# The first part of a two-layer kernel rebuilt: division by logarithm and Newton step, paired slot rounds, the shared expert in pieces

**Profiler page.** One profiled execution on the slowest core, in us unless ns is written; L12 is line 12 of the kernel. 1 busy time (PEld: TensorE's weight loads), 2 busy tenths in 40 slices (PEclk: granted clock), 3 DMA queues, 4 the chain that ended last, 5 costly groups with the idle time before them and its releaser, 6 DMA issues.

```text
span 1312.9 us, 16207 instructions
## 1 busy us (share of the span) xinstructions
PE 1129.1 (86%) x5233; PEld 725.3 (55%) x5233; DVE 751.9 (57%) x1030; ACT 502.5 (38%) x884; POOL 405.3 (31%) x293
## 2 busy tenths in 40 slices
PE   0299989873999998997778569999999999999997
PEld 0243434331444444443334258888888888888886
DVE  7889898984665565455555443345334543554332
ACT  2254544531433433343333343344334533453331
POOL 5624343411765776566665500000000000000000
PEclk9999999996999999998988869999999999999999
DMA  5691211112999999999999952222522162224220
GB/s 172 231 340 33 77 55 49 60 68 80 365 371 366 359 370 355 361 360 362 355 360 368 320 176 97 96 97 79 210 96 85 68 246 98 89 73 153 96 72 32
DMA packets 66272, 252.73 MB, mean 192 GB/s; under 512 B 8081, under 2 KB 16529, under 8 KB 57297
## 3 DMA queue, kind: packets, MB, share of 16 engines
q1 hardware_dynamic: 54448, 234.26, 49.2%
q0 software_dynamic: 11776, 17.83, 6.1%
HBM read 229.52 MB, written 27.00 MB: 195 GB/s over the span
## 4 chain that ended last, share of the span: by engine, by line
PE 52%; DMA 17%; issue 2%; ACT 2%; DVE 2%; POOL 1%; SPq 0%; DVEq 0%; POOLq 0%; ACTq 0%
PE bank L1240 27%; PE bank L1253 12%; DMA gu_raw<-in_moe_gu 7%; DMA side_sb<-in_side_u 7%; PE bank L1136 6%; PE bank L1183 3%; PE bank L1162 3%; DMA acc_odd<-y_e,sidx_now 2%; DMA acc_even<-y_e,sidx_now 1%; PE bank L1044 1%; PE bank L1147 1%; ACT L605 1%; ACT gu_raw L611 1%; DMA wkv_tmp<-acc_odd 1%; DVE slot_key L812 0%
## 5 line engine op out<-in xcount | busy, mean ns | idle before, releaser
L1136 PE MATMUL bank<-gu_raw,xs 128*64 128x352 f32 x1024 | 183.3, 505 | 40.2 <-DMA gu_raw<-in_moe_gu 39.2
L1240 PE MATMUL bank<-x1f_hi,dn_hi 128*128 128x512 f32 x512 | 201.0, 393 | 5.9 <-DVE x1f_lo L983 3.2
L1240 PE MATMUL bank<-x1f_lo,dn_hi 128*128 128x512 f32 x512 | 200.0, 391 | 0.0
L1240 PE MATMUL bank<-x1f_hi,dn_lo 128*128 128x512 f32 x512 | 200.0, 391 | 0.0
L957 DVE TENSOR_TENSOR gu_raw<-gu_raw,bank 128x512 f32<-128x512 f32 x64 | 44.0, 687 | 214.8 <-ACT gu_raw L628 214.8
L1136 PEld LDWEIGHTS bank<-gu_raw,xs 128*64 128x64 f32 x1024 | 75.7, 146 | 139.6 <-issue 109.2
L628 ACT ACTIVATE gu_raw<-bank 128x512 f32<-128x512 f32 x64 | 38.3, 599 | 263.3 <-PE bank L1240 263.3
L1098 PE MATMUL bank<-x,sgu 128*128 128x512 f32 x264 | 116.6, 598 | 4.8 <-DVE h_sh L800 4.8
L1240 PEld LDWEIGHTS bank<-x1f_hi,dn_hi 128*128 128x128 f32 x512 | 96.6, 189 | 28.7 <-ACT gu_raw L611 5.2
L748 DVE RECIPROCAL wkv_tmp<-wkv_tmp 128x512 f32<-128x512 f32 x32 | 107.3, 3353 | 1.1
L1240 PEld LDWEIGHTS bank<-x1f_hi,dn_lo 128*128 128x128 f32 x512 | 96.6, 189 | 20.3
(11 more groups left out here) (130 smaller groups left out, 1881.5 us busy)
## 6 DMA issues: line engine op xcount, KB each, us to landing
gu_raw<-in_moe_gu SPq DMA_DIRECT2D x64, 1408.0 KB, 21.7
dn_raw<-in_ffn_w SPq DMA_DIRECT2D x64, 768.0 KB, 4.3
dn_raw<-in_moe_down SPq DMA_DIRECT2D x64, 512.0 KB, 21.9
dn_raw<-in_moe_tail SPq DMA_DIRECT2D x64, 192.0 KB, 23.2
side_sb<-in_side_u SPq DMA_DIRECT2D x32, 256.0 KB, 6.4
x_rows<-xrow SPq DMA_DIRECT2D x4, 1152.0 KB, 5.6
x_sb<-in_x_u SPq DMA_DIRECT2D x16, 256.0 KB, 2.9
acc_even<-y_sh SPq DMA_DIRECT2D x16, 256.0 KB, 2.2
```

The lines of the kernel that those rows point to most:

```text
L1136: mm = pe.matmul(moe_bank[s][side * CAP:(side + 1) * CAP, 0:I], xs[:, s4, j, :], gu_raw[:, at:at + I], start=j == 0, stop=j == NJ - 1)
L1240: mm = pe.matmul(dst[:, :], w[:, s, at:at + P], x[c % 2][:, j * T:(j + 1) * T], start=j == 0 and n == 0, stop=j == NJ - 1 and n == 2)
```

**Old kernel.**

| | us |
|---|---|
| median of three runs | 1318.04 |
| profiled execution | 1314.72 |
| its span | 1312.9 |
| TensorE busy, mean clock 0.958 | 1129.1 |
| VectorE busy | 751.9 |
| ScalarE busy | 502.5 |
| GpSimd busy | 405.3 |
| GpSimd, one 128x512 product (L343) | 1.262 |
| last division of layer 0 starts its final product | 277.6 |

**Reference program.**

```python
# cond, in both layers (r = x, k = v = fside)
tf = sigmoid(sum(time_emb)); decay = exp(-exp(w)) * (0.5 + 0.5 * tf)
ek = exp(min(k, 30)); ekv = ek * v
nf, df = forward scans of (ekv, ek);  nb, db = backward scans   # a = a * decay + x
euk = exp(min(u + k, 30))
num = nf + nb - ekv + euk * v;  den = df + db - ek + euk
out = sigmoid(r) * (num / max(den, 1e-8)) * (0.8 + 0.2 * tf)
# layer 0 network: E, K, H, I = 64, 6, 512, 352; CAP = 64; shared width 704
scores = softmax(x @ gate_w.T); topk_w, topk_i = top_k(scores, 6)
pos = place of the token in its expert; valid = pos < 64       # by order of tokens over all 2048
y = sum of topk_w * valid * (silu(x @ w_gate[e]) * (x @ w_up[e])) @ w_down[e]
shared = (silu(x @ sw_gate) * (x @ sw_up)) @ sw_down
x = x + y + shared
# layer 1: x = x + (silu(gate) * up) @ w_down, with gate, up of the WKV output, 2048 wide
```

**Modification.** The division by the reciprocal instruction becomes, in layer 0, a first guess exp(-ln(den)) on ScalarE, left in PSUM, and a Newton step on VectorE whose sign is taken back by a negated scale. The gate becomes a sigmoid on ScalarE over two units at once, and GpSimd multiplies it into the numerator. Slot rounds run in three passes and not four: batches 0 and 1 in one pass on 128 partitions, then batch 2 with the best of both, then batch 3. The copy of x0 is left out, since the ratio writes into a ring of nine tiles. The early loops are unrolled by hand in one order for every engine. The shared expert's pieces are spread: batches 0 and 1 whole and gate and up of batch 2 before the experts, its down product and all of batch 3 among the experts (14 groups of four experts with such pieces, and not 10). Layer 1 keeps its reciprocal.

```diff
+            def first_guess(unit):                      # ScalarE
+                act.wait_ge(S["den_floored"], unit + 1)
+                if unit:
+                    act.wait_ge(S["wkv_ready"], unit)
+                act.activation(seed[:, :], den_inv, ACT.Ln).then_inc(S["log_done"], 1)
+                act.wait_ge(S["log_done"], unit + 1)
+                act.activation(seed[:, :], seed[:, :], ACT.Exp, scale=-1.0).then_inc(S["seed_ready"], 1)
+            def ahead(unit):
+                exp_key(unit + 1)
+                first_guess(unit)
+                exp_bonus(unit + 1)
+            def gates(pair):
+                act.wait_ge(x_in[pair % 2], (pair // 2 + 1) * DMA)
+                act.activation(x_sb[:, pair % 2, :, :], x_sb[:, pair % 2, :, :], ACT.Sigmoid).then_inc(S["gate_ready"], 1)
-                act.activation(one_en[:, :], x_sb[:, j % 2, :], ACT.Exp, scale=-1.0).then_inc(x_used[j % 2], 1)
-                act.activation(one_en[:, :], one_en[:, :], ACT.Copy, bias=1.0).then_inc(S["t_ready"], 1)
-                act.activation(x0[:, j * T:(j + 1) * T], wkv_out[:, j * T:(j + 1) * T], ACT.Copy).then_inc(S["x0_ready"], 1)
...
+            def ratio(unit):                            # VectorE
+                V.tensor_tensor(den_inv, den_inv, seed[:, :], ALU.mult).then_inc(S["wkv_chain"], 1)
+                V.scalar_tensor_tensor(out=den_inv, in0=den_inv, scalar=2.0, in1=seed[:, :],
+                                       op0=ALU.subtract, op1=ALU.mult).then_inc(S["wkv_chain"], 1)
+                V.scalar_tensor_tensor(out=x0_of(b, unit % NJ)[:, :], in0=num[:, :], scalar=neg_scale[:, unit:unit + 1],
+                                       in1=den_inv, op0=ALU.mult, op1=ALU.mult).then_inc(S["wkv_ready"], 1)
-                    wkv(V.scalar_tensor_tensor(out=den[:, :], in0=den[:, :], scalar=DEN_FLOOR, in1=one_en[:, :],
-                                               op0=ALU.max, op1=ALU.mult))
...
+            def unit_step(unit):
+                if unit:
+                    vec.wait_ge(S["den_floored"], unit)
+                den_scans(unit)
+                if unit:
+                    ratio(unit - 1)
+                    vec.wait_ge(S["wkv_ready"], unit)
+                num_scans(unit)
+                if unit + 1 < NU:
+                    cap_key(unit + 1)
+                floor_den(unit)
+                if unit + 1 < NU:
+                    cap_bonus(unit + 1)
...
+            PASS_AT = (keys[:, 2 * CAP:], keys[0:E, :], keys[0:E, CAP:])
...
+                pool.tensor_tensor(num[:, :], num[:, :], x_sb[:, (unit // 2) % 2, unit % 2, :], ALU.mult).then_inc(S["numer_ready"], 1)
...
             for off in range(4):
                 step(Expert(0, off), th=off >= 1, dn=off >= 2)
+            for tt in range(TT):
+                group(0, base=4 * (1 + tt), late=lambda off: late_down(0, tt, off))
             for m in range(SM):
-                group(0, base=4 * (1 + m), late=lambda off: late_gate_up(m, off))
+                group(0, base=4 * (1 + TT + m), late=lambda off: late_gate_up(m, off))
             for tt in range(TT):
-                group(0, base=4 * (1 + SM + tt), late=lambda off: late_down(tt, off))
+                group(0, base=4 * (1 + TT + SM + tt), late=lambda off: late_down(1, tt, off))
```

More of the change, by code:

```diff
@@ L134, in adaln_ffn_kernel @@
             silu_sh = sb("silu_sh", [P, T], stack=early)
-            x0 = sb("x0", [P, NJ * T], stack=early)
+            lasting = [sb(f"lasting{n}", [P, T], stack=early) for n in range(4)]
             sgu = sb("sgu", [P, NJ, SGW], stack=early)
@@ L255, in _ @@
-            load_unit(1, 1)
-            sp.dma_start(sum_odd[0:NT, :], x_rows).then_inc(S["acc_init"], DMA)
+            load_ahead(1)
+            sp.wait_ge(S["zero_ready"], 1)
+            for tt in range(2 * TT):
+                sp.dma_start(sum_even[NT - 2 * T + tt * P:NT - 2 * T + (tt + 1) * P, :], y_sh[:, 0, :]).then_inc(S["zero_sent"], DMA)
+            for unit in range(2, 6):
+                load_ahead(unit)
+                load_gu(Expert(0, unit - 2), first=True)
+                load_dn(Expert(0, unit - 2), first=True)
@@ L257, in _ @@
+            load_ahead(6)
+            first_summand(0)
+            load_ahead(7)
+            first_summand(1)
+            load_ahead(8)
+            store_rows(0, 0)
+            store_rows(0, 1)
+            load_ahead(9)
+            store_x0(0)
+            store_rows(0, 2)
+            load_ahead(10)
+            store_rows(0, 3)
+            first_summand(2)
+            load_ahead(11)
+            first_summand(3)
+            load_ahead(12)
             sp.dma_start(sum_odd[NT:NT + CAP, :], x_rows[0:CAP, :]).then_inc(S["acc_init"], DMA)
@@ L258, in _ @@
             sp.dma_start(sum_even[NT:NT + CAP, :], x_rows[0:CAP, :]).then_inc(S["acc_init"], DMA)
-            sp.wait_ge(S["zero_ready"], 1)
+            load_ahead(13)
+            store_x0(1)
             for tt in range(TT):
[L261 to L266, removed]
@@ L288, in _ @@
                 load_dn(Expert(0, E - 4 + off))
+            sp.wait_ge(S["late_sent"], DMA)
+            store_late(1)
             def load_tiles(c, g):
@@ L330, in _ @@
             store_out(B - 1)
-            for tt in range(TT):
-                sp.wait_ge(y_sent[tt], (B - 1) * DMA)
+            for n in range(2):
+                sp.wait_ge(y_sent[n], TT * DMA)
             sp.wait_ge(S["xrow_sent"], B * DMA)
@@ L395, in _ @@
             gather(Expert(0, 2))
-            for tt in range(TT):
-                pool.wait_ge(y_sent[tt], (B - 1) * DMA)
-            pool.wait_ge(S["acc_init"], (3 + TT) * DMA)
+            for n in range(2):
+                pool.wait_ge(y_sent[n], TT * DMA)
+            pool.wait_ge(S["zero_sent"], 2 * TT * DMA)
+            pool.wait_ge(S["acc_init"], (B + 2) * DMA)
             def group(i, unit, base=0, gathers=True, first=False):
@@ L454, in softmax_exp, with copy_row, copy_keys @@
                 ins.then_inc(S["pexp_ready"], 1)
[L456 to L461, removed]
+            def copy_row(b, tt):
+                if tt == 0 and b:
+                    act.wait_ge(S["xrow_sent"], b * DMA)
+                act.wait_ge(S["turn_done"], turns(ROW, b, tt))
+                act.activation(xrow[:, tt, 0:C], turn_at(ROW, b, tt)[:, :], ACT.Copy).then_inc(S["turn_copied"], 1)
+            def copy_keys(b):
+                at = slice(E, 2 * E) if b == 1 else slice(0, E)
+                act.wait_ge(S["turn_done"], turns(MASK, b))
+                if b > 1:
+                    act.wait_ge(S["best_ready"], b - 1)
+                act.activation(keys[at, 2 * CAP:2 * CAP + T], bank[1][at, :], ACT.Copy).then_inc(S["turn_copied"], 1)
             def shared_silu(b, m):
@@ L515, in _ @@
[L515 to L520 removed]
+                if b * TT + tt > 1:
+                    act.wait_ge(y_sent[tt % 2], (b * 2 + tt // 2) * DMA)
+                if b * TT + tt == 0:
+                    act.wait_ge(S["zero_sent"], 2 * TT * DMA)
+                act.activation(y_sh[:, tt % 2, :], sh_bank[tt][:, :], ACT.Copy).then_inc(S["sh_y_ready"], 1)
@@ new lines, in _ @@
+            exp_tables()
+            exp_key(0)
+            exp_bonus(0)
+            gates(0)
+            gates(1)
+            exp_tables()
+            for unit in range(3):
+                ahead(unit)
+            ahead(3)
+            gates(2)
+            shared_silu(0, 0)
+            shared_silu(0, 1)
+            exp_tables()
+            ahead(4)
+            softmax_exp(0)
+            ahead(5)
+            copy_row(0, 0)
+            gates(3)
+            shared_silu(0, 2)
+            exp_tables()
@@ new lines, in _ @@
+            copy_row(0, 1)
+            ahead(6)
+            shared_silu(0, 3)
+            exp_tables()
+            copy_row(0, 2)
+            ahead(7)
+            gates(4)
+            shared_silu(0, 4)
+            copy_row(0, 3)
+            copy_keys(0)
+            shared_silu(0, 5)
+            exp_tables()
+            ahead(8)
+            shared_y(0, 0)
+            shared_y(0, 1)
+            ahead(9)
+            softmax_exp(1)
+            shared_y(0, 2)
+            gates(5)
+            exp_tables()
@@ new lines, in _ @@
+            ahead(10)
+            shared_y(0, 3)
+            shared_silu(1, 0)
+            exp_tables()
+            ahead(11)
+            copy_row(1, 0)
+            gates(6)
+            shared_silu(1, 1)
+            copy_row(1, 1)
+            shared_silu(1, 2)
+            exp_tables()
+            ahead(12)
+            copy_row(1, 2)
+            copy_keys(1)
+            shared_silu(1, 3)
+            exp_tables()
+            ahead(13)
+            softmax_exp(2)
+            gates(7)
@@ new lines, in _ @@
+            shared_silu(1, 4)
+            copy_row(1, 3)
+            shared_silu(1, 5)
+            exp_tables()
+            ahead(14)
+            for tt in range(TT - 1):
+                shared_y(1, tt)
+                copy_row(2, tt)
```

(181 more changed lines are left out.)

505 lines of the change are left out of this document (223 added, 282 removed).

**Forecast.** VectorE was taken to bound the part up to the first expert gather: 53.6 - 27 + 3 + 11 = about 41 us off it, plus 5 to 8 us less waiting. So 1318 - 47 + 2 = about 1273 us, range 1257 to 1297.

**After the run.** Slower: a run takes 0.66% more time than it did.

The changed kernel takes 1327.65 us, the median of 20 runs (1319.96 to 1334.74), beside 1318.19 us (20 runs) for the kernel before: a ratio of 1.0066, 95% interval 1.005 to 1.0082. It is slower by two thirds of a per cent, where 1273 us was forecast. Its profiled execution took 1323.89 us, with a span of 1322.1 us and a mean TensorE clock of 0.94.

A forecast was written before the change was run, and what follows sets the result against it.

The forecast's parts named there:

- VectorE's time does set the end of the first part: Up to the first expert gather at 312.99 us, VectorE was said to set the pace, busy 60.5 of 70 us.
- The removed passes: On VectorE before the first expert gather, sixteen reciprocals of 3.35 us were to go, 53.6 us in all.
- slot rounds: On VectorE, 32 to 24 searches and 28 to 21 cuts were to save 11 us.
- The two Newton passes: Two added VectorE passes per unit, a product and a scalar_tensor_tensor reading the seed, were to cost some 27 us.
- An earlier gather: The gather was to leave near 266 us, with the weight stream shifting with it and the final matmuls starting that much earlier.
- The step that failed: In VectorE's sum for the first part, the floor was to become a plain tensor_scalar, about 3 us less.
- GpSimd's seventh operation: One more GpSimd operation in each unit was to fit: some 9.1 us a unit, 145 us for all sixteen.
- The second step that failed: Before the gather, exps issued a unit ahead were to save 5 to 8 us of waiting, with TensorE needing less than VectorE.
- The third, a small one: In the expert stage, batch 2's deferred down product was to fit TensorE's gaps; 2 MB more traffic, some 3 us at worst.
- The slow case that was named: ScalarE's single queue makes each unit wait 3 us for its seed, sixteen times: about 1325 us; chance of slower 0.04.

**Why the prediction was wrong.**

It said 1273 us, in 1257 to 1297; the time was 1327.65 us, and the forecast gain became a loss of 0.66%. The main cause is that the rebuilt order puts three VectorE operations of each unit beside GpSimd, where they took 67.9 us in all and not the 34.8 us that the forecast comes to. The first expert gather, which ends the first part, left at 315.18 us where 266 us was forecast.

**What was right.** VectorE's time does set the end of the first part: a run that lengthened its caps and floor by 12.3 us in all moved the first gather by 12.3 us, and one that shortened them by 34.1 us moved it by 32.0 us. The removed passes were sized well: 53.6 us of reciprocals gone, slot rounds 10.8 us cheaper (11 were reckoned). The two Newton passes took 21.5 us where 27 were reckoned. An earlier gather does shift the end: with it at 283.15 us the kernel took 1295.9 us.

**The step that failed.** Each unit has two caps (the limits on the inputs of its exponentials) and a floor (the lower limit of its denominator). The caps were left out of the sum as unchanged, and the floor was to become 3 us cheaper. That is the main cause of the outcome. The kernel before ran most caps while GpSimd stood idle, with a median of 0.43 us for the first cap over its 32 uses. The rebuilt order puts both caps and the floor right behind the scans, just where GpSimd makes its last three products and sums of the unit, all in SBUF. There each took 1.40 to 1.42 us in the mean: the caps cost 45.2 and not 22.7 us, the floor 22.7 us in place of 15.1. Against the forecast that is 22.5 + 10.6 = 33 us on the engine that sets the gather. Giving these three operations one operand in PSUM, with the same values and the same order, brought them to 33.8 us together, the gather to 283.15 us and the kernel to 1295.9 us, 1.9% below the kernel before. These 32 us are what turned a gain into a loss.

The Trainium skill states a rule for this (SBUF — State Buffer, Who interferes with whom): VectorE and GpSimd share one pair of SBUF ports, a VectorE operation in a two-port mode, which tensor_scalar can enter, contends with GpSimd for it, one with two inputs in SBUF contends with a GpSimd operation that reads SBUF, and whichever comes first blocks the other in full. The runs here agree: 1.40 to 1.42 us for tensor_scalar beside GpSimd, 0.40 us for the one floor that began first (GpSimd's sum then took 1.36 and not 1.26 us), 1.64 to 1.69 us with two inputs in SBUF, and 0.68 to 0.74 us with one of them in PSUM. The forecast priced GpSimd's seventh operation only by whether GpSimd had time for it, and not by what it keeps VectorE from.

**The second step that failed.** The forecast had VectorE wait 5 to 8 us less in all than before, since exponentials are issued a unit ahead, and held that TensorE needs less time there than VectorE. VectorE waited longer: 54 us to the gather in the changed kernel and 52 us with the caps and floor repaired (283 - 231.25), beside 45 us before. The rise stands in one place, products that wait for the SiLU of the shared expert: 31.8 us and not 7.2. The traces lead on from there. ScalarE's SiLUs waited 35.9 us in all for TensorE's gate and up matmuls (2.7 us before), and TensorE waited 43.8 us in all for ScalarE's copies of turned rows (3.7 us before), which in the hand-written order stand in one queue with the exponentials, seeds and SiLUs. From 60 to 130 us the kernel before kept TensorE busy for 67.8 us at a clock of 1.00, longer than VectorE's 60.5 us; the forecast rested on this stretch and misread it, though over the whole first part TensorE does need less (213.7 and 268.3 us). The changed kernel had it busy for 35.8 us there, at a clock of 0.73. No run alters the place of those copies alone, or tells the order from the clock, so this is read from the traces and not shown by an edit.

Forecast were some 39 us of waiting (45 - 6) and 227 us of work (268.3 - 41); the repaired kernel had 52 and 231. These 13 + 4 us are the 17 us between the forecast gather (266 us) and the one of the repaired kernel. The 4 us of work are a net of several terms: the final product of a unit, with both inputs in SBUF, took 15.0 and not 12.0 us in all, small tensor_scalar operations of the routing took 9.5 and not 5.1 us, and the Newton passes took 5.4 us less than reckoned. A reordering of the end of the first part, with the logits of the last batch ahead of two down products and of gate and up pieces, did not win the 17 us back: the logits came 8.3 us earlier, the gather 11.8 us later, for the pieces put off then ran on TensorE up to 324 us. Which other order would do better was not tried.

**The third, a small one.** The expert stage was to grow by 2 to 3 us and grew by 7.4 (457.9 to 465.3). Of the 2 MB of added traffic 1 MB, the store of batch 2's rows, falls into this stage; the load comes in the dense network, where the DMA share is 0.31. Without the store the stage took 462.5 us, 2.8 us less, which agrees with 1 MB at the 343 GB/s of the stage but is no more than the stage differs from kernel to kernel. The other 4.6 us were not traced. TensorE, whose added pieces were to fit into gaps, was busy 18 us longer in the stage (401.5 and not 383.4 us); no run tests whether that is the cause.

**The slow case that was named** had each unit wait about 3 us for its seed on ScalarE, and TensorE run dry, for about 1325 us. The wait for the seed did not come: the one such wait in VectorE's list was 4.7 us, in the last unit. TensorE did run dry from 60 to 130 us, but by its waits for row copies, and VectorE's idle time grew by some 10 us in all and not by 48. That 1325 us lies near the measured 1327.65 us is chance: repairing caps and floor, which that case doesn't mention, took 32 us off the kernel.

**What to carry to other kernels.**

When an order is rebuilt, an operation that is "unchanged" must be priced anew by what runs beside it: look up whether its short time in the profile was measured with GpSimd idle. If VectorE and GpSimd have to work side by side on SBUF, try an operand of VectorE's pass in PSUM; for a limit a single broadcast column was enough here, and that edit of three operations was worth 32 us. And before a path on one engine is shortened, ask how much of the next engine's queue is to fit into what is left, stretch by stretch: an engine that needs less in the sum can be the busier one where it counts.

**What the runs showed of the hardware.**

- The same cap of 128x512 fp32 took 0.42 us with GpSimd idle and about 1.5 us when it began beside a GpSimd operation of 1.26 us; rewriting it with two inputs in SBUF made it 1.64 us in the mean, and with a broadcast column in PSUM as the second input 0.69 us, beside GpSimd all the same.
- The same two-input pass with a limit in a broadcast column took 1.69 us in the mean with the column in SBUF and 0.74 us with it in PSUM.
- Not every VectorE pass on SBUF alone is held: searches for eight maxima ran in 0.73 us beside GpSimd in the kernel before.
- A VectorE floor of 128x512 that began 0.17 us before a GpSimd sum took 0.40 us, and the sum took 1.36 and not 1.26 us.
- TensorE's mean granted clock up to the gather was 0.85 in the changed kernel and 0.96 before. From 60 to 130 us it was 0.73 with TensorE busy for 35.8 us, and 1.00 with it busy for 67.8 us. In the changed kernel TensorE stood idle for 8 us up to 78.9 us; from 77 to 84 us its granted clock was 0.50, and six gate and up matmuls took 5.04 us, where six of the same tiles took 2.74 us at 85.6 us. Matmuls of the shared expert's gate and up took 665 to 674 ns in the mean and not 598.
